# Two residual 3x3 convolutions on TensorE: high and low part of h in one tile, their seam rows copied by one transfer

## The chip, the cores and the metric

The kernel runs on one core of a Trainium2 chip. The time is the device time of one execution in microseconds (us). Engines are called as in the profile: PE is TensorE (PEld its weight loads), DVE VectorE, ACT ScalarE, POOL GpSimd, SP SyncE; SPq is the queue from which SP issues transfers (DMAs).

## What is computed

Layer 0 is a residual block on 16 images of 16 channels and 512 x 512 pixels. Layer 1 takes the difference of each pixel to its left neighbour, quantises it and fits a plane to each 8 x 8 block of the first image; this result is added to the left neighbour of every pixel in all 16 images.

```python
def _L0_conv_ref(x, w1, b1, w2, b2):
    out = _conv2d_same(x, w1, b1)
    out = jax.nn.relu(out)
    out = _conv2d_same(out, w2, b2)
    return out + x

def _L1_conv_ref(x):
    x_left = jnp.pad(x[..., :W - 1], ((0, 0), (0, 0), (0, 0), (1, 0)))
    xc = x - x_left
    In_max = jnp.abs(xc).max()
    x1 = part_quant1(xc, In_max, BIT, en=1)
    ...
    d = c.reshape(B, Wb, Hb, N, wl * wl).transpose(0, 1, 2, 4, 3)[0]
    ...
    return rr + x_left
```

Only the block fit of the first image enters `rr`, so the bulk of the work is the two convolutions of layer 0.

## The kernel before

**Tiling.** The 16 images go in 8 pairs. A step `s` (584 of them, 73 for each pair) takes 8 image rows x 16 channels on the 128 partitions, for both images of the pair, and moves on by 7 rows. Neighbouring steps share one row, whose 16 partitions alternate between the slices E and O; this is the seam. A 3x3 convolution of one step is 18 matmuls of 512 columns on PE: 2 images x 3 horizontal taps x 3 products (high weight by high data, high weight by low data, low weight by high data). High and low are the two parts of a float32 number split for TensorE's float32r type.

**Stages of a step.** SP loads x into `xt`; ACT makes `xh` and POOL `xl`; PE computes conv1 into the PSUM bank `P1`; ACT writes the high part of h = relu(conv1) into `hh` (`relu`, L706), and DVE the low part into `hl` (`low`, L986). Each of the two has a ring of HR = 4 slots. A step's h lacks its bottom row, which only the next step has in full; SP copies it, from the next step's slot into this one's, by transfers inside SBUF of 16 partitions x 1056 numbers: one for `hh`, one for `hl`. PE then computes conv2 from `hh` and `hl` into `P2`, DVE adds x (`y_of`, L968), POOL adds the layer 1 result (L618), SP stores. Before a convolution ACT seeds its PSUM bank from the other one (L683 for conv1, L699 for conv2).

**Order.** Every engine runs one loop over t, written by hand. PE does conv1 of step t and then conv2 of step t - 3 (LAG = 3), which waits on `h_split` (low part made) and on `seam_in` of its slot. SP does, in this order: the loads of x for step t + 2; load of the layer 1 result for step t - 3 (from step 219 on); the stores of step t - 5; `seams` of step t - 1; and the layer 1 transfers where due. So the seams that conv2 of step s needs are those of step s + 1, and stand in SP's iteration s + 2, behind the stores of step s - 3. SP waits in `store` for POOL's sum (`added`), and in `load_x` for `y_done`. The layer 1 work runs on DVE, ACT and POOL beside this between steps 16 and some 290. A second copy of the main stage (tag b) is skipped at run time.

Of the kernel before, what the change touches and what calls it, by code (L numbers as in the profile page):

```python
# [5 lines left out]
F32 = mybir.dt.float32  # L6
F32R = mybir.dt.float32r
# [19 lines left out]
TW = 16 + 2 * PITCH  # L27

LAG = 3
XR, HR, YR, OR, RR, DR = 7, 4, 3, 2, 3, 3  # L30
# [68 lines left out]
def uses(ring, s, of=lambda u: True):  # L99

    return sum(1 for u in range(s % ring, s + 1, ring) if of(STEPS[u]))
# [15 lines left out]
def only_if(eng, flag):  # L117

    return nullcontext() if flag is None else eng.If(eng.value_load(flag, min_val=0, max_val=1) != 0)
# [31 lines left out]
def build(nc, x, w1, b1, w2, b2, out):  # L151
    with ExitStack() as ctx:
        p = Program(nc, ctx)
        p.x, p.out = x, out
        p.y_scr = nc.dram_tensor("y_scratch", [2 * HELD, C, H, W], F32, kind="Internal").ap()
        p.d_scr = nc.dram_tensor("d_scratch", [C, H, W], F32, kind="Internal").ap()
        p.rr_scr = nc.dram_tensor("rr_scratch", [C, H, W], F32, kind="Internal").ap()
        p.ab_scr = nc.dram_tensor("ab_scratch", [2, H, W], BF16, kind="Internal").ap()
        p.g_scr = nc.dram_tensor("guess_scratch", [1, INNER], F32, kind="Internal").ap()
        p.stat_scr = nc.dram_tensor("stat_scratch", [H // 8, W // GW, STATS * 4], F32, kind="Internal").ap()  # L160


        p.wh = {(c, k, q): p.sb(f"w{c}h{k}{q}", [128, 3, 128], F32R) for c in (1, 2) for k in "nf" for q in (0, 1)}
        p.wl = {(c, k, q): p.sb(f"w{c}l{k}{q}", [128, 3, 128], F32R) for c in (1, 2) for k in "nf" for q in (0, 1)}
        p.keep = p.sb("keep", [128, 2])
        p.bias1 = p.sb("bias1", [128, 3])
        p.bias2 = p.sb("bias2", [128, 3])
        p.odd_only = p.sb("odd_only", [128, 1])
        p.even_only = p.sb("even_only", [128, 1])
        p.amax = p.sb("amax", [128, 1])  # L170
        p.scales = p.sb("scales", [128, 4])
        p.flag = p.sb("flag", [1, 1], I32)
        p.P1 = ctx.enter_context(nc.psum_tensor("P1", [128, 4, W], F32))
        p.P2 = ctx.enter_context(nc.psum_tensor("P2", [128, 4, W], F32))

        p.w1, p.b1, p.w2, p.b2 = w1, b1, w2, b2
        main_stage(p, "a", None)
        verdict_stage(p)
        main_stage(p, "b", p.flag[0:1, 0:1])
# [49 lines left out]
def main_stage(p, tag, flag):  # L229
# [6 lines left out]
    def sem(name):  # L236
        return p.sem(f"{name}_{tag}")

    def sb(name, shape, dt=F32):
        return p.sb(f"{name}_{tag}", shape, dt, stage)  # L240
# [2 lines left out]
    xt = sb("xt", [128, XR, 2, W])  # L243
    xh = sb("xh", [128, 2, TW], F32R)
    xl = sb("xl", [128, 2, TW], F32R)
    hh = sb("hh", [128, HR, TW], F32R)
    hl = sb("hl", [128, HR, TW], F32R)
    yt = sb("yt", [128, YR, 2, PITCH])
    diff = sb("diff", [128, DR, 2, W])
    ot = sb("ot", [128, OR, 2, W])  # L250
# [47 lines left out]
    h_high = sem("h_high")  # L298
    h_split = sem("h_split")
    seam_in = [sem(f"seam_in{i}") for i in range(HR)]  # L300
# [122 lines left out]
    def _(sp):  # L423
# [20 lines left out]

        def seams(u):
            i = (u.s - 1) % HR
            sp.wait_ge(h_high, u.s + 1)
            sp.dma_start(hh[u.top, i, 16:TW].bitcast(F32), hh[u.top, u.s % HR, 16:TW].bitcast(F32)
                         ).then_inc(seam_in[i], 16)
            sp.wait_ge(h_split, u.s + 1)  # L450
            sp.dma_start(hl[u.top, i, 16:TW].bitcast(F32), hl[u.top, u.s % HR, 16:TW].bitcast(F32)
                         ).then_inc(seam_in[i], 16)

        def store(u):
# [84 lines left out]
        with only_if(sp, flag):  # L539
# [13 lines left out]
            for t in range(N + LAG + 2):  # L553
# [10 lines left out]
                u = t - LAG  # L564
                if HELD * TILES <= u < N:
                    load_result(STEPS[u])
                u = t - LAG - 2
# [7 lines left out]
                if 1 <= t <= N and not STEPS[t - 1].first:  # L575
                    seams(STEPS[t - 1])
# [192 lines left out]
    @block.tensor  # L769
    def _(pe):  # L770
        def conv(P, bank, slot, high, low, c, u, done, seeded):
            kind = "f" if u.first else "n"
            if flag is None and u.s in (0, 1, 2, TILES):
                pe.wait_ge(w_ready, SETS.index((c, kind, u.q)) + 1)
            wh, wl = p.wh[c, kind, u.q], p.wl[c, kind, u.q]
            for i in range(2):
                if (c, u.s) in HALVES and i == 0:
                    pe.wait_ge(half_seeded, HALVES[c, u.s])
                else:
                    pe.wait_ge(seeded, u.s + 1)  # L780
                out = P[:, 2 * bank + i, :]
                for k in range(3):
                    at = 15 + i * PITCH + k
                    nc.tensor.matmul(out, wh[:, k, :], high[:, slot, at:at + W], start=False, stop=False,  # L784
                                     skip_group_check=True)
                    nc.tensor.matmul(out, wh[:, k, :], low[:, slot, at:at + W], start=False, stop=False,  # L786
                                     skip_group_check=True)
                    last = nc.tensor.matmul(out, wl[:, k, :], high[:, slot, at:at + W], start=False, stop=(k == 2),  # L788
                                            skip_group_check=True)
                if i:  # L790
                    last.then_inc(done, 1)
                elif (c, u.s + 1) in HALVES:
                    last.then_inc(half_done, 1)

        with only_if(pe, flag):
            if flag is None:
                pe.wait_ge(zeroed, 1)
                for i in range(4):
                    nc.tensor.matmul(P1[:, i, :], zero[:, 0:128], zero[:, :], start=True, stop=True).then_inc(bits_set, 1)
                    nc.tensor.matmul(P2[:, i, :], zero[:, 0:128], zero[:, :], start=True, stop=True).then_inc(bits_set, 1)  # L800
                for i in range(WARM):
                    nc.tensor.matmul(P2[0:INNER, i % 4, :], zero[:, 0:INNER], zero[:, :], start=True, stop=True
                                     ).then_inc(bits_set, 1)
            pe.wait_ge(edges, 1)
            for t in range(N + LAG):
                if t < N:
                    u = STEPS[t]
                    pe.wait_ge(x_split, t + 1)
                    conv(P1, t % 2, t % 2, xh, xl, 1, u, conv1_done, seed1)
                if t >= LAG:  # L810
                    s = t - LAG
                    u = STEPS[s]
                    pe.wait_ge(h_split, s + 1)
                    if not u.last:
                        pe.wait_ge(seam_in[s % HR], 32 * uses(HR, s, takes_seam))
                    conv(P2, s % 2, s % HR, hh, hl, 2, u, conv2_done, seed2)

    @block.vector
# [333 lines left out]
```

## Time and profile before

| | us |
|---|---|
| median of 3 runs | 4959.98 |
| lowest and highest run | 4958.66 and 4962.48 |
| profiled execution | 4954.55 |
| its span in the trace | 4952.6 |
| PE busy in it | 4915.0 (99%) |

In the rows below, a time is in us from the start of the span. A timeline row has the start, the duration, the engine, the line, the operation and the tiles that it writes and reads; square brackets at its end tell how long the engine was idle before it, and what released it ("issue": nothing that the profile shows). Matmuls overlap in the pipeline, so their pace is read from start to start or from their count in a stretch, and their duration (0.39 us) is longer than their pace. The time to landing of a transfer counts from the start of its issue.

### The profile page before, as it was taken

To read this page: it belongs to the slowest core of one execution; us is meant where nothing else is said; L and a number is where in the kernel's file an instruction comes from. 1 tells how busy PE (TensorE), PEld (TensorE's weight loads), DVE (VectorE), ACT (ScalarE), POOL (GpSimd) and SP (SyncE) were. 2 spreads that over 40 slices of the span, in tenths; PEclk is the share of its full clock that TensorE was granted. 3 is DMA by queue.
4 is the path that set the end of the run, shared out by engine and by line. 5 is a ranking of instruction groups with operands and counts; after the bars stand their busy time and mean duration, and the time that the engine had idled before them with its cause. 6 is when DMAs were issued, how large, how long until landed. Compare 5 with 4: busy or idle time off the path is not lost. (4 is left out here: it accounts for less than half of the span.)

```text
span 4952.6 us, 61268 instructions
## 1 busy us (share of the span) xinstructions
PE 4915.0 (99%) x21048; PEld 3967.9 (80%) x21048; DVE 4281.3 (86%) x3620; ACT 2636.5 (53%) x2488; POOL 2930.3 (59%) x1098
## 2 busy tenths in 40 slices
PE   8999999999999999999999999999999999999998
PEld 6888888888888888788888888888888888888886
DVE  5778888888888889999788888888888888888876
ACT  4555555555555555555555555555555555555553
POOL 2234444444444446777666666666666666666665
PEclk9999999999999999999999999999999999999999
DMA  4667766666666666777688888888888888888864
GB/s 123 170 169 193 184 178 159 166 162 167 157 165 160 165 157 177 186 190 185 189 255 253 260 260 259 258 254 260 259 259 253 258 260 259 253 260 259 259 171 130
DMA packets 675723, 1032.55 MB, mean 208 GB/s; under 512 B 207435, under 2 KB 272971, under 8 KB 675403
## 3 DMA queue, kind: packets, MB, share of 16 engines
q1 hardware_dynamic: 674434, 1028.45, 73.8%
q8 instruction: 171, 2.80, 0.2%
q14 instruction: 150, 1.22, 0.1%
q10 hardware_dynamic: 968, 0.08, 0.0%
HBM read 546.37 MB, written 403.88 MB: 192 GB/s over the span
## 5 line engine op out<-in xcount | busy, mean ns | idle before, releaser
L608 POOL TENSOR_TENSOR xl_a<-xt_a,xh_a 128x1024 fp32r<-128x1024 f32 x584 | 1424.9, 2440 | 1991.0 <-ACT xh_a L668 1978.0
L784 PE MATMUL P<-hh_a,w2hn 128*128 128x512 f32 x3456 | 1368.7, 396 | 4.6 <-issue 2.4
L788 PE MATMUL P<-hh_a,w2ln 128*128 128x512 f32 x3456 | 1369.8, 396 | 0.0
L784 PE MATMUL P<-xh_a,w1hn 128*128 128x512 f32 x3456 | 1363.4, 394 | 5.2 <-POOL xl_a L608 5.2
L786 PE MATMUL P<-xl_a,w1hn 128*128 128x512 f32 x3456 | 1365.8, 395 | 0.0
L786 PE MATMUL P<-hl_a,w2hn 128*128 128x512 f32 x3456 | 1365.5, 395 | 0.0
L788 PE MATMUL P<-xh_a,w1ln 128*128 128x512 f32 x3456 | 1362.6, 394 | 0.0
L976 DVE TENSOR_TENSOR diff_a<-yt_a 128x1024 f32<-128x1024 f32 x584 | 1314.8, 2251 | 5.2
L699 ACT ACTIVATE P<-P,bias,keep 128x1024 f32<-128x1024 f32 x573 | 674.8, 1178 | 1168.0 <-PE P L788 1168.0
L683 ACT ACTIVATE P<-P,bias,keep 128x1024 f32<-128x1024 f32 x573 | 674.4, 1177 | 1058.6 <-PE P L788 1037.1
L618 POOL TENSOR_TENSOR ot_a<-yt_a,rt_a 128x1024 f32<-128x1024 f32 x365 | 1200.4, 3289 | 16.2 <-DVE yt_a L968 15.3
L968 DVE TENSOR_TENSOR yt_a<-P,xt_a 128x1024 f32<-128x1024 f32 x584 | 713.9, 1222 | 500.9 <-ACT P L699 340.0
L986 DVE SCALAR_TENSOR_TENSOR hl_a<-P,hh_a 128x1024 fp32r<-128x1024 f32 x584 | 710.8, 1217 | 108.5 <-ACT hh_a L706 108.5
L784 PEld LDWEIGHTS P<-xh_a,w1hn 128*128 128x128 f32 x3456 | 653.1, 189 | 161.5 <-POOL xl_a L608 6.1
L784 PEld LDWEIGHTS P<-hh_a,w2hn 128*128 128x128 f32 x3456 | 651.5, 189 | 160.3 <-issue 6.3
L788 PEld LDWEIGHTS P<-hh_a,w2ln 128*128 128x128 f32 x3456 | 651.9, 189 | 158.2
L786 PEld LDWEIGHTS P<-hl_a,w2hn 128*128 128x128 f32 x3456 | 649.7, 188 | 157.0
L786 PEld LDWEIGHTS P<-xl_a,w1hn 128*128 128x128 f32 x3456 | 651.5, 189 | 151.9
L788 PEld LDWEIGHTS P<-xh_a,w1ln 128*128 128x128 f32 x3456 | 650.7, 188 | 151.8
L981 DVE TENSOR_REDUCE maxes_a<-diff_a 128x1 f32<-128x1024 f32 x584 | 705.4, 1208 | 0.0
L668 ACT ACTIVATE xh_a<-xt_a 128x1024 fp32r<-128x1024 f32 x584 | 612.9, 1050 | 15.0 <-DMA xt_a<-in_x 15.0
L706 ACT ACTIVATE hh_a<-P 128x1024 fp32r<-128x1024 f32 x584 | 594.6, 1018 | 3.0 <-PE P L788 3.0
(118 smaller groups left out, 1687.2 us busy)
## 6 DMA issues: line engine op xcount, KB each, us to landing
xt_a<-in_x SPq DMA_DIRECT2D x1168, 192.0 KB, 3.4
out<-ot_a SPq DMA_DIRECT2D x730, 192.0 KB, 2.7
fy_a<-y_scratch SPq DMA_DIRECT2D x96, 1024.0 KB, 5.7
out<-fy_a SPq DMA_DIRECT2D x96, 1024.0 KB, 5.4
y_scratch<-yt_a SPq DMA_DIRECT2D x438, 192.0 KB, 2.7
xt_a<-in_x SPq DMA_DIRECT2D x1168, 64.0 KB, 3.1
rt_a<-rr_scratch SPq DMA_DIRECT2D x365, 192.0 KB, 3.3
hh_a<-hh_a SPq DMA_DIRECT2D x576, 66.0 KB, 2.4
```

Source lines behind the costliest of these rows:

```text
L608: nc.gpsimd.tensor_tensor(out=data(xl, s % 2), in0=xt[:, s % XR, :, :], in1=data(xh, s % 2).bitcast(F32), op=ALU.subtract).then_inc(x_spli ...
L618: nc.gpsimd.tensor_tensor(out=ot[:, i, :, :], in0=yt[:, u.s % YR, :, 0:W], in1=r, op=ALU.add).then_inc(added, 1)
L668: nc.scalar.activation(data(xh, s % 2), xt[:, s % XR, :, :], ACT.Copy).then_inc(x_high, 1)
L683: nc.scalar.activation(bank(P1, u.s), bank(P1, u.s + 1), ACT.Identity, bias=p.bias1[:, kind:kind + 1], scale=0.0 if u.first else p.keep[:, ...
L699: nc.scalar.activation(bank(P2, u.s), bank(P2, u.s + 1), ACT.Identity, bias=p.bias2[:, kind:kind + 1], scale=0.0 if u.first else p.keep[:, ...
L784: nc.tensor.matmul(out, wh[:, k, :], high[:, slot, at:at + W], start=False, stop=False, skip_group_check=True)
L786: nc.tensor.matmul(out, wh[:, k, :], low[:, slot, at:at + W], start=False, stop=False, skip_group_check=True)
L788: last = nc.tensor.matmul(out, wl[:, k, :], high[:, slot, at:at + W], start=False, stop=(k == 2), skip_group_check=True)
L968: nc.vector.tensor_tensor(out=yt[:, i, :, 1:W + 1], in0=bank(P2, u.s), in1=xt[:, u.s % XR, :, :], op=ALU.add).then_inc(y_done, 1)
L976: nc.vector.tensor_tensor(out=diff[:, d, :, :], in0=yt[:, i, :, 1:W + 1], in1=yt[:, i, :, 0:W], op=ALU.subtract).then_inc(y_diff, 1)
L981: nc.vector.tensor_reduce(maxes[:, u.s:u.s + 1], diff[:, u.s % DR, :, :], op=ALU.max, axis=AX.XY, apply_absolute_value=True).then_inc(y_ma ...
L986: nc.vector.scalar_tensor_tensor(out=data(hl, s % HR), in0=bank(P1, s), scalar=0.0, in1=data(hh, s % HR).bitcast(F32), op0=ALU.max, op1=AL ...
```

## The change

The tiles `hh` and `hl` become one tile `h` with the two parts side by side in each slot; `hh` and `hl` are now views of it. The tile takes the same bytes as the two had. `seams` issues one transfer of 16 partitions x 2 x 1056 numbers where it issued two of 16 x 1056. The wait on `h_high` goes, the wait on `h_split` stays, and PE waits for 16 on `seam_in` per use in place of 32.

```diff
-    hh = sb("hh", [128, HR, TW], F32R)
-    hl = sb("hl", [128, HR, TW], F32R)
+    h = sb("h", [128, HR, 2, TW], F32R)
+    hh, hl = h[:, :, 0, :], h[:, :, 1, :]
...
             i = (u.s - 1) % HR
-            sp.wait_ge(h_high, u.s + 1)
-            sp.dma_start(hh[u.top, i, 16:TW].bitcast(F32), hh[u.top, u.s % HR, 16:TW].bitcast(F32)
-                         ).then_inc(seam_in[i], 16)
             sp.wait_ge(h_split, u.s + 1)
-            sp.dma_start(hl[u.top, i, 16:TW].bitcast(F32), hl[u.top, u.s % HR, 16:TW].bitcast(F32)
+            sp.dma_start(h[u.top, i, :, 16:TW].bitcast(F32), h[u.top, u.s % HR, :, 16:TW].bitcast(F32)
                          ).then_inc(seam_in[i], 16)
...
-                        pe.wait_ge(seam_in[s % HR], 32 * uses(HR, s, takes_seam))
+                        pe.wait_ge(seam_in[s % HR], 16 * uses(HR, s, takes_seam))
```

SP's queue at the start of the program, from the loads of x for step 4 (L430 to L432) over the first seam, that of step 1, to the seam of step 2. Before:

```order
L430 DMA xt_a<-in_x 96x1x512 x2
L431 DMA xt_a<-in_x 16x2x512
L432 DMA xt_a<-in_x 16x2x512
L448 DMA hh_a<-hh_a 16x1056 [waits h_high_a]
L451 DMA hl_a<-hl_a 16x1056 [waits h_split_a]
L430 DMA xt_a<-in_x 96x1x512 x2
L431 DMA xt_a<-in_x 16x2x512
L432 DMA xt_a<-in_x 16x2x512
L448 DMA hh_a<-hh_a 16x1056 [waits h_high_a]
L451 DMA hl_a<-hl_a 16x1056 [waits h_split_a]
```

The same place in the changed kernel:

```order
L430 DMA xt_a<-in_x 96x1x512 x2
L431 DMA xt_a<-in_x 16x2x512
L432 DMA xt_a<-in_x 16x2x512
L448 DMA h_a<-h_a 16x2x1056 [waits h_split_a]
L430 DMA xt_a<-in_x 96x1x512 x2
L431 DMA xt_a<-in_x 16x2x512
L432 DMA xt_a<-in_x 16x2x512
L448 DMA h_a<-h_a 16x2x1056 [waits h_split_a]
```

Nothing changes its place; each seam is one entry of the queue instead of two.

SP's queue in the middle of the program, from the layer 1 loads (L501 and L504 before, L498 and L501 after) and the loads of x for step 236 over the stores of step 229 to the seam of step 233. Before:

```order
L501 DMA cd_a<-d_scratch 128x8x128 [waits c_term2_a,c_raw_a,b_stored_a]
L504 DMA ca_a<-ab_scratch 128x8x128 x2
L430 DMA xt_a<-in_x 96x1x512 [waits y_done_a]
L430 DMA xt_a<-in_x 96x1x512
...
L458 DMA out<-ot_a 16x6x512 [waits added_a]
L458 DMA out<-ot_a 16x6x512
L458 DMA out<-ot_a 16x2x512
L448 DMA hh_a<-hh_a 16x1056 [waits h_high_a]
L451 DMA hl_a<-hl_a 16x1056 [waits h_split_a]
```

The same place in the changed kernel:

```order
L498 DMA cd_a<-d_scratch 128x8x128 [waits c_term2_a,c_raw_a,b_stored_a]
L501 DMA ca_a<-ab_scratch 128x8x128 x2
L430 DMA xt_a<-in_x 96x1x512 [waits y_done_a]
L430 DMA xt_a<-in_x 96x1x512
...
L455 DMA out<-ot_a 16x6x512 [waits added_a]
L455 DMA out<-ot_a 16x6x512
L455 DMA out<-ot_a 16x2x512
L448 DMA h_a<-h_a 16x2x1056 [waits h_split_a]
```

The seam still stands behind the stores, and these still behind their wait for POOL's sum (`added`).

## Rows read from the trace of the kernel before

**Rows 1.** The page, parts 1 and 2: busy time of engines, and TensorE's clock.

```profile
PE 4915.0 (99%) x21048; PEld 3967.9 (80%) x21048; DVE 4281.3 (86%) x3620; ACT 2636.5 (53%) x2488; POOL 2930.3 (59%) x1098
...
PEclk9999999999999999999999999999999999999999
```

**Rows 2.** Table of stretches for PE: stretch, length, busy (matmuls), clock, DMA share, GB/s.

```profile
1000.00:1050.00 50.00, 50.00 (x217) 1.00 0.60 155
1950.00:2000.00 50.00, 49.08 (x211) 1.00 0.74 188
2550.00:2600.00 50.00, 50.00 (x216) 1.00 0.89 272
```

**Rows 3.** The waits: who waited for whom, us in total, times, longest.

```profile
PE P L784 <- issue: 4.6, 3, 2.2
```

**Rows 4.** Timeline of SP and PE, first seam and first conv2.

```profile
36.20 0.57 SPq L448 DMA_DIRECT2D hh_a<-hh_a  x1
36.81 0.59 SPq L451 DMA_DIRECT2D hl_a<-hl_a  x1
...
40.08 0.47 PE L784 MATMUL P<-hh_a,w2hf 128*128 128x512 f32 x1 [2.17 <-issue]
```

**Rows 5.** The tile hl_a, stretch 36 to 37.5 us: that one transfer's landing.

```profile
DMA to landing us min/median/max: 3.2/3.2/3.2
```

**Rows 6.** Timeline, during and after conv2 of step 0, to conv2 of step 1.

```profile
40.17 2.43 POOL L608 TENSOR_TENSOR xl_a<-xt_a,xh_a 128x1024 fp32r<-128x1024 f32 x1 [8.31 <-ACT xh_a L668]
...
45.82 1.23 DVE L968 TENSOR_TENSOR yt_a<-P,xt_a 128x1024 f32<-128x1024 f32 x1 [2.45 <-ACT P L699]
...
46.96 2.57 DVE L1008 CAST w2hn<-fy_a 128x96 fp32r<-128x96 f32 x3
...
50.90 0.47 PE L784 MATMUL P<-hh_a,w2hn 128*128 128x512 f32 x1 [2.22 <-DVE w2ln L1014]
```

**Rows 7.** Timeline, stores and seam of SP ahead of conv2 of step 232.

```profile
1982.78 2.40 POOL L618 TENSOR_TENSOR ot_a<-yt_a,rt_a 128x1024 f32<-128x1024 f32 x1
...
1985.30 2.93 SPq L458 DMA_DIRECT2D out<-ot_a  x3
...
1988.87 0.59 SPq L451 DMA_DIRECT2D hl_a<-hl_a  x1
...
1991.41 0.47 PE L784 MATMUL P<-hh_a,w2hn 128*128 128x512 f32 x1 [0.93 <-issue]
```

**Rows 8.** Timeline, the same ahead of conv2 of step 239.

```profile
2043.32 2.39 POOL L618 TENSOR_TENSOR ot_a<-yt_a,rt_a 128x1024 f32<-128x1024 f32 x1
...
2046.15 2.50 SPq L458 DMA_DIRECT2D out<-ot_a  x3
...
2048.70 0.56 SPq L448 DMA_DIRECT2D hh_a<-hh_a  x1
...
2051.86 0.47 PE L784 MATMUL P<-hh_a,w2hn 128*128 128x512 f32 x1 [1.47 <-issue]
```

**Rows 9.** The page, part 6: size and median us to landing of transfers.

```profile
xt_a<-in_x SPq DMA_DIRECT2D x1168, 192.0 KB, 3.4
out<-ot_a SPq DMA_DIRECT2D x730, 192.0 KB, 2.7
...
hl_a<-hl_a SPq DMA_DIRECT2D x576, 66.0 KB, 2.5
```

**Rows 10.** Timeline of SP and PE in an ordinary step.

```profile
2504.20 0.59 SPq L451 DMA_DIRECT2D hl_a<-hl_a  x1
...
2505.26 0.40 PE L784 MATMUL P<-hh_a,w2hn 128*128 128x512 f32 x1
```

**Rows 11.** The waits of SP's queue for the low part.

```profile
SPq L451 <- DVE hl_a L986: 155.7, 116, 3.5
```

**Rows 12.** Groups of instructions: the same matmul of conv2 and of conv1.

```profile
L784 PE MATMUL P<-hh_a,w2hn 128*128 128x512 f32 x3456 | 1368.7, 396 | 4.6 <-issue 2.4 <-DVE w2ln L1014 2.2
...
L784 PE MATMUL P<-xh_a,w1hn 128*128 128x512 f32 x3456 | 1363.4, 394 | 5.2 <-POOL xl_a L608 5.2
```

## The prediction

> **What bounds the kernel now.** I read the page first. PE is busy in 4915.0 of 4952.6 us, and its granted clock is at the full level of 2.4 GHz in every slice [rows 1]. The table of stretches then says that this is a pace and not an artefact of long durations: PE starts 216 or 217 matmuls in 50 us, be the DMA engines busy to 0.60 or to 0.89 [rows 2]. That is 50 / 216 = 0.231 us per matmul (a little more, as those that straddle an edge are counted), and nothing but PE's own stream sets it. So a change outside PE can only act where PE stands idle. Next come the waits, for where that is: apart from waits for x in the first microseconds and one for a weight tile (below), PE waited 4.6 us for something that the profile calls issue, in three pieces [rows 3]. The stretch that holds one of the pieces starts 211 matmuls and not 216 [rows 2]. The change touches the copy of the seam row, so the question is which of these waits are waits for a seam.
>
> The timelines answer this. At 40.08 PE starts the first conv2 after 2.17 us of idle time [rows 4]. The low part's seam was issued at 36.81 and landed 3.2 us later, at 40.01 [rows 5]. This was the last thing that the matmul waited for. The two other pieces are at 1991.41 (0.93 us) and 2051.86 (1.47 us) [rows 7, 8]. In the first, the low part's seam went out at 1988.87, and 1988.87 + 2.5, the median landing of such a transfer [rows 9], is 1991.37. In the second, the low part's issue stood 0.60 us behind 2048.70, at 2049.30, and 2049.30 + 2.5 = 2051.80. All three pieces of "issue" therefore end 0.04 to 0.07 us after a low seam lands. Elsewhere the seam is early: in an ordinary step the low seam goes out at 2504.20 and lands at about 2506.7, while PE has begun a conv2 at 2505.26 without idle time [rows 10]. So it was not this seam's user, and the user starts one loop later, at 2505.26 + 36 x 0.231 = 2513.6. That leaves 6.9 us.
>
> **What the change removes and adds.** It takes away 576 issues on SP's queue, 0.59 us each and 340 us in all, and changes nothing on PE, ACT and DVE but the addresses of a slot. Nearly all of the 340 us are worth nothing, since SP does not set the end: it now arrives earlier at waits which it has anyway, such as 155.7 us for the low part [rows 11], and a seam that had 6.9 us to spare has more. The wait for the high part goes, but the wait for the low part stands behind it in the same queue and ends later, so no work behind the seams is held for longer than before. The high part now leaves later by its lead over the low part. PE needs both, so this costs nothing as long as the pair lands no later than the low part did. What PE can gain is one seam issue's distance at the three places where it waited.
>
> How late does the pair land? The trace has no transfer inside SBUF of 132 KB. The nearest rows: 66 KB inside SBUF land in 2.5 us and a store of 192 KB in 2.7 us, so 126 KB more cost 0.2 us there, and 66 KB more would cost 0.1 us. The other end is the load of x with 192 KB, 3.4 us [rows 9]. I take 2.6 us, since the store also starts from SBUF, and keep 2.5 to 3.4. The Trainium skill ("DMA: Bandwidth & Descriptors", "Anatomy of one DMA") has about 2.0 us fixed, plus the bytes at 436 GB/s, for a DMA of the GpSimd path; its slope would make the second 66 KB an estimated 0.15 us instead of my 0.1, and each of the three gains 0.05 us smaller.
>
> The low part's landing used to come 0.60 + 2.5 = 3.1 us after the start of the first issue. The pair's comes 2.6 us after it: 0.5 us earlier. The same page ("Issuing engines are not separate DMA queues") speaks against expecting much, since the sequencer time of starting a transfer is "usually small relative to the DMA itself"; here it is 0.6 beside 2.5 us, and by that rule alone the sum would be near zero.
>
> **First place, the start.** 0.57 + 0.04 us of issue go and the second 66 KB cost 0.1, so PE restarts 0.5 us earlier (0.2 to 0.7, the ends being a pair that lands 0.4 us slower than taken here, and one that lands as the high part alone). Does it keep this? Next late could be the low part of x for the following conv1; it was ready at 40.17 + 2.43 = 42.60 [rows 6], and 18 matmuls from 39.6 on end at 43.8. Then comes the 2.22 us wait for w2ln at 50.90 [rows 6]. This chain hangs on the same conv2: its end frees ACT's seed (L699), for which DVE's sum waits (45.82), and behind this on DVE stand the casts of the weights (46.96) that PE waits for (50.90). All of it moves by 0.5 us, and from there on PE runs on its own pace. The saving stays.
>
> **Second place, 1991.41.** Upstream of the seam SP saves 0.6 us per earlier step, but the stores in between are gated: POOL's sum ended at 1982.78 + 2.40 = 1985.18 and SP began to store at 1985.30 [rows 7]. So an earlier SP would win at most some 0.1 us there. The seams' first issue stands 0.60 us ahead of 1988.87, at 1988.27. Seam now at 1988.2, landing at 1988.2 + 2.6 = 1990.8 against 1991.37: 0.55 of the 0.93 us. **Third place, 2051.86.** POOL's sum ended at 2043.32 + 2.39 = 2045.71, SP began to store at 2046.15 [rows 8]. SP arrives 0.6 us earlier, after one saved issue or more, and is then held to about 2045.75: 0.4 us won. Seam at 2048.3, landing at 2050.9 against 2051.80: 0.9 of the 1.47 us. Together 1.45 us, with 0 and the whole of 0.93 + 1.47 = 2.4 as bounds. The lower one is not below zero by much, though the stores' long issues there (2.93 and 2.50 us for three) show a queue that can be held up in another way in another execution.
>
> **The sum.** 0.5 + 0.55 + 0.9 = 2.0 us less. Against the profiled execution this is 4954.55 - 2.0 = 4952.5, with a span of 4950.6. That execution lies 5.4 us under the median of the runs, so the median goes from 4960.0 to 4958.0. The three runs before lie 3.8 us apart. About 0.2%, 9.9 us, is what a measurement of this kernel can tell from no change, so the forecast is "same".
>
> **Rival 1: nothing is gained.** The three waits are waits for a seam, but the pair lands in 3.1 us or more, or the middle of the program falls otherwise in each execution, and new short waits take the place of the old. Time 4960. For it: the x loads' 3.4 us. Against it: the pair starts inside SBUF, like the 2.5 us rows.
>
> **Rival 2: slower, by a pair that lands late.** Mechanism: two pieces for each of 16 partitions in one transfer, taking longer than two transfers that overlap. Place: conv2 of the steps around 1900 to 2300 us, where PE has waited already. Point from which it decides: a landing of more than 3.1 us after the issue. Price: at 3.4 us, 0.3 us for each of the two places there and for a few steps beside them, 1 to 2 us in all, 4962. To be slower by 0.2% the pair would have to use up the 6.9 us of an ordinary step, that is to land after 3.1 + 6.9 = 10 us or more. No transfer class in rows 9 comes near this. How a transfer is spread over the DMA engines could do it; the Trainium skill (the same page, "Why a DMA increments its semaphore by 16 and not by 1") has the number of engines follow the outermost dimension, at most 16, and this is 16 partitions in the old and in the new form, so by that rule each engine only gets twice the bytes.
>
> **Rival 3: PE's pace moves with the layout.** A slot of `hh` is now two rows from the next and beside its `hl`. The one sign in the trace that h is read more slowly than x is 1368.7 against 1363.4 us for 3456 equal matmuls [rows 12], 5.3 us, and three such groups would make 16 us. If this came from where the slots lie, it could vanish (4942) or double (4974). Against it: the pace does not follow the load on SBUF [rows 2], the durations of matmuls are modelled, and conv2 has one wait more than conv1 to account for a difference. The image halves of a slot, at different places, take their turn in either layout.
>
> **How the numbers follow.** The forecast (a gain of 0.5 to 3 us) has 0.60, rival 1 has 0.22, rival 2 has 0.08 with 0.01 of it above 0.2%, and rival 3 has 0.10, split in two halves, of which nearly all lies outside 0.2%. Faster by over 0.2%: 0.05. Slower: 0.06. Within: 0.89. The range takes in the forecast, rivals 1 and 2 as far as 4962, and the spread of runs around a median: 4953 to 4963. Rival 3 stays outside.
>
> **What the next profile would show.** Right: one seam issue of 0.55 to 0.65 us per step in SP's queue; landing of the pair between 2.5 and 2.8 us as a median; first conv2 at 39.5 to 39.8 with about 1.6 us idle, and conv2 of step 1 at 50.4; still 216 or 217 matmuls in 50 us; PE's idle "issue" around 2000 us between 0 and 1.5 us in total; SP's wait for the low part grown by more than 100 us. Wrong: a pair that lands after more than 3.1 us, a conv2 group of matmuls whose mean differs from 396 ns by more than 1 ns, new waits of PE at L781 (the old L784) beyond 3 us, or a span that moved by more than 5 us.

## The result and the profile after

| | before | changed kernel |
|---|---|---|
| median of 4 runs, us | 4959.34 | 4930.47 |
| lowest and highest, us | 4958.66 and 4962.48 | 4928.53 and 4931.92 |
| span of the profiled execution, us | 4952.6 | 4926.6 |
| seam issues on SP's queue | 1152 | 576 |

The ratio of the times is 0.9943, with a 95% interval of 0.9931 to 0.9955. The changed kernel is 0.57% faster, clearly more than the 0.2% that a measurement can tell. The prediction said 4958.0 us, range 4953 to 4963, "same". It is wrong: 2 us less were forecast, and 29 came. The spans of the two profiled executions differ by 26.0 us; the other 3 us lie within the spread of the runs, 3.8 us before and 3.4 us after.

The waits of PE in the changed kernel (waiting instruction, releaser, us in total, times, longest):

```profile
PE P L781 <- issue: 4.6, 3, 1.8
```

The "issue" line answers to [rows 3] and has not moved: three pieces, 4.6 us. So the predicted gain did not come at all, and what did come is not in a wait: the others (for POOL, for w2ln) are within 0.2 us of what they were. The busy time of PE on the page, part 1, shows where it is:

```profile
PE 4889.5 (99%) x21048; PEld 3957.3 (80%) x21048; DVE 4272.7 (87%) x3620; ACT 2634.8 (53%) x2488; POOL 2929.5 (59%) x1098
```

The same 21048 matmuls keep PE busy for 25.5 us less than in [rows 1]; the span shrank by 26.0. PE itself got faster. Stretches of 50 us, as in [rows 2], show it barely; a stretch of 1000 us without any wait shows it well. Table of stretches for PE (stretch, length, busy and number of matmuls, clock, DMA share, GB/s), the kernel before:

```profile
3000.00:4000.00 1000.00, 1000.00 (x4290) 1.00 0.86 258
```

and the changed kernel:

```profile
3000.00:4000.00 1000.00, 1000.00 (x4313) 1.00 0.87 260
```

The clock is 1.00 of full speed in both, so it is not the clock. The exact pace comes from the timeline, from the start of conv1 of step 140 to that of step 180. Before:

```profile
1188.47 0.39 PE L784 MATMUL P<-xh_a,w1hn 128*128 128x512 f32 x1
...
1524.27 0.39 PE L784 MATMUL P<-xh_a,w1hn 128*128 128x512 f32 x1
```

The changed kernel:

```profile
1182.17 0.39 PE L781 MATMUL P<-xh_a,w1hn 128*128 128x512 f32 x1
...
1516.17 0.39 PE L781 MATMUL P<-xh_a,w1hn 128*128 128x512 f32 x1
```

That is 335.80 / 40 = 8.395 us per step before and 334.00 / 40 = 8.350 us after. Over 584 steps, 0.045 us each make 26.3 us, the whole of the span's change. The pace is strikingly steady: other sets of 40 steps, in the stages with and without layer 1 work, give 8.395 and 8.350 again. This is "pace" below.

Of the 0.045 us, conv2 has 0.032 (mean of the steps without a wait from 20 to 570, from first matmul to first matmul: 4.2070 to 4.1751 us) and conv1 0.013 (4.1882 to 4.1755), although nothing in conv1 was touched. The groups of matmuls, as in [rows 12], say the same more weakly, because their durations overlap:

```profile
L781 PE MATMUL P<-xh_a,w1hn 128*128 128x512 f32 x3456 | 1364.4, 395 | 5.4 <-POOL xl_a L605 5.4
...
L781 PE MATMUL P<-h_a,w2hn 128*128 128x512 f32 x3456 | 1356.4, 392 | 5.0 <-issue 2.7 <-DVE w2ln L1011 2.2
```

The x group rose by 1.0 us, while the h group fell by 12.3 and is now the faster of the two.

The seams, which the prediction was about. The page, part 6, to be held against [rows 9]:

```profile
h_a<-h_a SPq DMA_DIRECT2D x576, 132.0 KB, 3.3
```

The pair takes 3.3 us to land, not 2.6. That is past the 3.1 us from which on nothing is gained. The three places of [rows 4, 7, 8] in the timeline of the changed kernel:

```profile
36.09 0.65 SPq L448 DMA_DIRECT2D h_a<-h_a  x1
...
39.88 0.47 PE L781 MATMUL P<-h_a,w2hf 128*128 128x512 f32 x1 [1.81 <-issue]
```

```profile
1972.69 2.42 POOL L615 TENSOR_TENSOR ot_a<-yt_a,rt_a 128x1024 f32<-128x1024 f32 x1
...
1974.99 2.47 SPq L455 DMA_DIRECT2D out<-ot_a  x3
1977.51 0.66 SPq L448 DMA_DIRECT2D h_a<-h_a  x1
...
1981.10 0.47 PE L781 MATMUL P<-h_a,w2hn 128*128 128x512 f32 x1 [0.95 <-issue]
```

```profile
2036.28 1.88 SPq L455 DMA_DIRECT2D out<-ot_a  x3
2038.20 0.65 SPq L448 DMA_DIRECT2D h_a<-h_a  x1
...
2041.58 0.47 PE L781 MATMUL P<-h_a,w2hn 128*128 128x512 f32 x1 [1.79 <-issue]
```

The first pair landed 3.7 us after its issue, at 39.79 (the part alone took 3.2, [rows 5]):

```profile
DMA to landing us min/median/max: 3.7/3.7/3.7
```

The other two took 3.5 and 3.3 us, to 1981.01 and 2041.50. Each wait again ends 0.08 or 0.09 us after a landing, so these are waits for the seam as before. In size the first fell from 2.17 to 1.81 us, the second stayed (0.93 and 0.95), and the third grew from 1.47 to 1.79. SP's freed time went where it was expected to go, into a wait of its own; this answers to [rows 11]:

```profile
SPq L448 <- DVE h_a L983: 264.0, 214, 4.6
```

### The profile page after: what moved, and what is told of

Its sections match the earlier page's. It is cut to its first block and busy times, and to the rows that moved or that the text cites. A ratio compares the mean times of both kernels' runs of the same rounds, so it can differ in the third digit from the quotient of the medians.

```text
span 4926.6 us, 60692 instructions
## 1 busy us (share of the span) xinstructions
PE 4889.5 (99%) x21048; PEld 3957.3 (80%) x21048; DVE 4272.7 (87%) x3620; ACT 2634.8 (53%) x2488; POOL 2929.5 (59%) x1098
## 3 DMA queue, kind: packets, MB, share of 16 engines
q14 instruction: 144, 1.18, 0.1%
## 5 line engine op out<-in xcount | busy, mean ns | idle before, releaser
L783 PE MATMUL P<-h_a,w2hn 128*128 128x512 f32 x3456 | 1363.9, 395 | 0.0
L781 PE MATMUL P<-h_a,w2hn 128*128 128x512 f32 x3456 | 1356.4, 392 | 5.0 <-issue 2.7
L785 PE MATMUL P<-h_a,w2ln 128*128 128x512 f32 x3456 | 1359.4, 393 | 0.0
L983 DVE SCALAR_TENSOR_TENSOR h_a<-P,h_a 128x1024 fp32r<-128x1024 f32 x584 | 710.8, 1217 | 107.8 <-ACT h_a L703 107.8
L781 PEld LDWEIGHTS P<-h_a,w2hn 128*128 128x128 f32 x3456 | 647.3, 187 | 160.2 <-issue 6.3
L785 PEld LDWEIGHTS P<-h_a,w2ln 128*128 128x128 f32 x3456 | 650.6, 188 | 149.8
L783 PEld LDWEIGHTS P<-h_a,w2hn 128*128 128x128 f32 x3456 | 648.1, 188 | 150.9
L703 ACT ACTIVATE h_a<-P 128x1024 fp32r<-128x1024 f32 x584 | 594.0, 1017 | 2.9 <-PE P L785 2.9
```

The costliest lines, as they stand in the source:

```text
L983: nc.vector.scalar_tensor_tensor(out=data(hl, s % HR), in0=bank(P1, s), scalar=0.0, in1=data(hh, s % HR).bitcast(F32), op0=ALU.max, op1=AL ...
```

## The experiments

**Two theories for the faster pace.** Theory L: where h's slots lie in SBUF sets it. Theory T: fewer transfers, queue entries and semaphore increments set it. The change does both at once, so the first two runs do one each. In all tables a place is told as its remainder by 256 bytes.

**e1, the layout alone.** The two waits, the two transfers and PE's wait for 32 are as before.

```diff
-    hh = sb("hh", [128, HR, TW], F32R)
-    hl = sb("hl", [128, HR, TW], F32R)
+    h = sb("h", [128, HR, 2, TW], F32R)
+    hh, hl = h[:, :, 0, :], h[:, :, 1, :]
```

> The joined tile with the two old transfers (high part, then low part, each with its own wait; PE waits for 32). Theory L (the place of h's slots in SBUF sets PE's pace): the step pace is the 8.35 us of the changed kernel, time about 4931 us. Theory T (fewer transfers, queue entries and semaphore increments set it): the pace stays at 8.395 us, time about 4959 us.

Measured: 4934.31 us, ratio to before 0.9951 (0.9935 to 0.9968); pace 8.350 us.

```profile
3000.00:4000.00 1000.00, 1000.00 (x4313) 1.00 0.86 260
```

**e2, the transfer alone.** All high slots stand ahead of all low ones, so every address is the old one.

```diff
-    h = sb("h", [128, HR, 2, TW], F32R)
-    hh, hl = h[:, :, 0, :], h[:, :, 1, :]
+    h = sb("h", [128, 2, HR, TW], F32R)
+    hh, hl = h[:, 0, :, :], h[:, 1, :, :]
...
+            sp.dma_start(h[u.top, :, i, 16:TW].bitcast(F32), h[u.top, :, u.s % HR, 16:TW].bitcast(F32)
```

> One transfer for both parts, but all four high slots ahead of all four low slots, so that every slot has its old address. Theory L: the pace is the old 8.395 us per step, time 4959 to 4962 us (the pair lands 3.3 us after its issue, so the two waits near 2000 us don't shrink). Theory T: 8.35 us and about 4931 us.

Measured: 4957.58 us beside 4957.16 for the kernel before, ratio 0.9996 (0.9987 to 1.0006); pace 8.395 us.

```profile
3000.00:4000.00 1000.00, 1000.00 (x4290) 1.00 0.86 258
```

Theory L holds and T falls. The layout gives the whole pace, the single transfer gives nothing that can be told from no change: PE's waits for "issue" were 5.5 us in e2 and 4.5 us in e1. That e1 lies 3.8 us above the changed kernel is not pace: its profiled execution, 2.4 us longer, has one more wait of PE, 2.1 us for ACT's seed (L683).

**What about the place counts?** Theory R: the remainders of the slots by 256 bytes. Theory D: that high and low lie near each other. In the kernel before, slots are 4288 bytes apart, so four successive slots have four remainders (128, 64, 0, 192), and the low tile lies 17152 bytes on, a multiple of 256, so a low part always has the remainder of its high part. In the changed kernel it lies 192 further on. All weight tiles lie at 128; the two slots of x are at 128 and 64 (high), 0 and 192 (low). The following runs move h about. The tiles behind it in SBUF move along by the size of a gap, but the convolutions read none of these; in e1, e3, f1 and g4 their remainders stay as well.

**e3, separate tiles, slots 4352 bytes apart (a multiple of 256).**

```diff
-    hh = sb("hh", [128, HR, TW], F32R)
-    hl = sb("hl", [128, HR, TW], F32R)
+    hh = sb("hh", [128, HR, TW + 16], F32R)
+    hl = sb("hl", [128, HR, TW + 16], F32R)
```

> The kernel before with two separate tiles and two transfers, each slot 64 bytes longer, so that slots are 4352 bytes apart, a multiple of 256, and all begin at the same remainder. Theory L by remainder (the slots' address modulo a small power of two counts): the pace leaves 8.395 us, to either side by 0.02 us per step or more, and has no difference between the four slots. Theory L by distance (what counts is that high and low lie near each other): 8.395 us stays, 4959 us. Theory T: 8.395 us too.

Measured: pace 8.380 us, 4946.39 us in one run. The size expected for R (0.02 us) was missed by a little, and one part of its expectation failed: two kinds of slots remained, even ones with 4.168 us for conv2 and odd ones with 4.220. Slots 0 and 2 were now equal, and so were 1 and 3, while the kernel before has four different values. Even and odd steps still differ in their weight tiles, which all have one remainder, and in the slot of x that conv1 reads. In k2, m1 and m2 below both slots of x have one remainder and the weight tiles differ as ever, and even and odd steps take the same time. This points to x, although conv2 does not read it; no run tests it by itself.

**f1, the same remainders in a joined tile.**

```diff
-    h = sb("h", [128, HR, 2, TW], F32R)
+    h = sb("h", [128, HR, 2, TW + 16], F32R)
```

> The changed kernel (joined tile, one transfer) with each slot half 64 bytes longer: all eight high and low parts begin at the same remainder by 256 bytes, as in the run of separate tiles with slots 4352 bytes apart, but each high part lies beside its low part. Theory R (the remainder by 256 of the slots decides the pace): 8.380 us per step as in that run, about 4946 to 4949 us. Theory D (nearness of high and low decides): 8.350 us, about 4931 us.

Measured: pace 8.380 us, 4947.98 us, and conv2 at 4.168 and 4.220 us. High and low are now neighbours, and the pace is that of e3. Theory D falls.

**g4, every address moved by 256 bytes.**

```diff
+    sb("gap", [128, 64])
     hh = sb("hh", [128, HR, TW], F32R)
     hl = sb("hl", [128, HR, TW], F32R)
```

> The kernel before with a gap of 256 bytes ahead of both tiles, so that every remainder by 256 stays and every address of h changes. Theory R: 8.395 us per step exactly, 4957 us. If a larger remainder (512 and up) or the address itself counted: another pace.

Measured: pace 8.395 us, 4955.35 us beside 4953.78. The slots' conv2 times are those of the kernel before to 0.001 us (4.183, 4.226, 4.201 and 4.217).

**f2, f3 and f4: offset of low to high, and moves by 64 and by 32 bytes.**

```diff
# f2: e3 with a gap of 192 bytes between the tiles
+    sb("gap", [128, 48])
     hl = sb("hl", [128, HR, TW + 16], F32R)
# f3: e3 with a gap of 64 bytes ahead of both
+    sb("gap", [128, 16])
     hh = sb("hh", [128, HR, TW + 16], F32R)
# f4: the changed kernel with a gap of 32 bytes ahead of h
+    sb("gap", [128, 8])
     h = sb("h", [128, HR, 2, TW], F32R)
```

> Separate tiles, slots 4352 bytes apart, two transfers, and a gap of 192 bytes ahead of the low tile, so that a low part lies 192 bytes on from its high part by remainder, as in the changed kernel, while all slots of one kind are alike. Theory R: the pace leaves 8.380 us; if the offset of low to high is what the changed kernel gained by, it comes to between 8.33 and 8.36 us per step, time 4920 to 4940 us. Theory D: 8.380 us or 8.395 us, since high and low are 17 KB apart.

> Separate tiles, slots 4352 bytes apart, two transfers, and a gap of 64 bytes ahead of both tiles: high and low keep the same remainder as one another, but both another one than before (192 in place of 128). Theory R, by h's own remainder: the pace leaves 8.380 us by 0.01 us or more per step. Theory R, only by the offset between low and high: 8.380 us stays, about 4946 us. Theory D: 8.380 us stays too.

> The changed kernel with its joined tile moved by 32 bytes, all else alike. If only the remainder in steps of 64 bytes counts, or only offsets inside h: 8.350 us per step, 4931 us. If the place inside 64 bytes counts too: another pace, by 0.01 us or more per step.

Measured: f2 8.373 us (4942.99 us), f3 8.413 us (4966.24), f4 8.377 us (4945.60). Each is a pace of its own; a move of 32 bytes (f4) already counts. f2 lies outside what was expected, so the offset of 192 alone does not bring the changed kernel's pace. f3 is the slowest layout of all and slower than the kernel before, with no wait and no instruction added.

**g1, g2 and g3: the kernel before with 128, 64 and 192 bytes between its tiles.**

```diff
     hh = sb("hh", [128, HR, TW], F32R)
+    sb("gap", [128, 32])   # g1; 16 in g2, 48 in g3
     hl = sb("hl", [128, HR, TW], F32R)
```

> The kernel before with a gap of 128 bytes between its two tiles of h, nothing else. Theory R (remainders by 256 bytes of a slot's high and low part decide the pace): another pace than 8.395 us per step, different by 0.01 us or more, to a side that isn't known; the four slots get four new pairs of remainders. Theory D (nearness): 8.395 us.

> The same with a gap of 64 bytes. Theory R: a third pace. Theory D: 8.395 us.

> The same with a gap of 192 bytes, which gives each low part the offset to its high part, by remainder, that it has in the changed kernel, with high slots at four remainders instead of two. Theory R: if the offset of low to high is the greater part of the gain, 8.36 to 8.38 us per step, time 4935 to 4950 us. Theory D: 8.395 us and 4957 us.

Measured: 8.378, 8.365 and 8.358 us per step (4945.29, 4938.56 and 4932.93 us in one run each, beside 4953.78). One line that adds a gap of 192 bytes gives 0.037 of the 0.045 us, a little more than was expected of it (8.36 to 8.38). All nine layouts of h with the x tiles and the weights in place:

| low minus high, by 256 | pace, us per step |
|---|---|
| 0 | 8.395 (before, e2, g4), 8.380 (e3, f1), 8.413 (f3) |
| 64 | 8.365 (g2) |
| 128 | 8.378 (g1) |
| 192 | 8.350 (changed kernel, e1), 8.358 (g3), 8.373 (f2), 8.377 (f4) |

Equal remainders of high and low are the slow case here: the best of them (8.380) is slower than all six others, though than g1 (8.378) by 0.002 us only. The kernel before had just this. It is a tendency of these nine and no rule: with other places of the weights (m2 below) an offset of 192 gives 8.387.

**e4, the x tiles joined in the same way.**

```diff
-    xh = sb("xh", [128, 2, TW], F32R)
-    xl = sb("xl", [128, 2, TW], F32R)
+    xx = sb("xx", [128, 2, 2, TW], F32R)
+    xh, xl = xx[:, :, 0, :], xx[:, :, 1, :]
```

> The changed kernel with xh and xl joined in the same way (slots of the high and low part of x side by side; no transfer exists for them). Theory L: conv1 changes its pace too, by up to the 0.045 us per step that conv2's layout gave, so between 4905 and 4931 us, or slower by as much. Theory T: 8.35 us and 4931 us as they are.

Measured: 4936.47 us, ratio to before 0.9956 (0.9940 to 0.9973); pace 8.360 us. The place of x counts, but this one is 0.010 us slower than the changed kernel's. Joining is not a merit in itself; x's low part already had an offset of 128.

**A test of the explanation: build the best layout from slot times.** Each layout gave conv2 times for single slots. For (high, low) at (0, 192) they were the shortest: 4.157 us in odd steps of the changed kernel and 4.158 us in even steps of g3. At (128, 64) even steps took 4.192 us in the changed kernel and in f2 but 4.175 in g3, and odd ones 4.204; at equal remainders it was 4.168 to 4.227. k1 puts all slots of h at (0, 192), and k2 those of x too; k3 is the changed kernel again.

```diff
# k1
-    h = sb("h", [128, HR, 2, TW], F32R)
-    hh, hl = h[:, :, 0, :], h[:, :, 1, :]
+    sb("gap", [128, 32])
+    h = sb("h", [128, HR, 2 * TW + 32], F32R)
+    hh, hl = h[:, :, 0:TW], h[:, :, TW:2 * TW]
...
+            both = h[u.top, :, 0:2 * TW].rearrange("p r (k w) -> p r k w", k=2)[:, :, :, 16:TW]
+            sp.dma_start(both[:, i].bitcast(F32), both[:, u.s % HR].bitcast(F32)
# k2, besides: the gap goes ahead of the x tiles
-    xh = sb("xh", [128, 2, TW], F32R)
-    xl = sb("xl", [128, 2, TW], F32R)
+    sb("gapx", [128, 32])
+    xx = sb("xx", [128, 2, 2 * TW + 32], F32R)
+    xh, xl = xx[:, :, 0:TW], xx[:, :, TW:2 * TW]
```

> The changed kernel with every slot of h at remainder 0 (high) and 192 (low) by 256 bytes; one transfer as before. If times of single slots carry over from one layout to another: the two best pairs seen were both at 0 and 192, 4.156 us per conv2 in odd steps (changed kernel) and 4.158 us in even ones (the 192 byte gap), so 4.157 + 4.177 = 8.335 us per step, 584 x 0.015 = 9 us under the changed kernel, about 4922 us. If they don't carry over: anywhere between 8.34 and 8.42 us.

> The same, and the two slots of xh and xl at 0 and 192 as well. If the rule for h holds for x: conv1 comes from 4.177 to about 4.157 us too, 8.315 us per step, about 4911 us. If the earlier run with x joined (8.360 us, two slots at 128/64 and 0/192) is the better guide: conv1 about 4.172 us, 8.33 us per step, 4920 us.

> The changed kernel as it is: 8.350 us per step, 4930 us, as the yardstick of this call.

| | median, us | ratio to before (95% interval) | pace, us |
|---|---|---|---|
| before, run beside them | 4960.62 | | |
| k3, the changed kernel | 4931.40 | 0.9944 (0.9927 to 0.9960) | 8.350 |
| k1, h at (0, 192) | 4920.34 | 0.9922 (0.9906 to 0.9939) | 8.333 |
| k2, x and h at (0, 192) | 4913.72 | 0.9909 (0.9892 to 0.9925) | 8.320 |

k1 was forecast at 8.335 us and about 4922 us, and its conv2 took 4.157 or 4.158 us in every slot. So the time of the pair (0, 192) carried over. Slot times do not carry over in general, as (128, 64) in g3 shows. k2 came between its two expectations (8.315 and 8.33). It is the fastest version of this study, 17.7 us below the changed kernel and 46.9 us below the kernel before. Its matmuls in the 1000 us stretch:

```profile
3000.00:4000.00 1000.00, 1000.00 (x4329) 1.00 0.87 261
```

**k4, m1 and m2: the weights.** PE also reads its weights from SBUF, so their place may matter too. They lay at remainder 128 so far. k4 moves them by 64 bytes in the kernel before; m1 and m2 move them in k2, by 64 and by 128. Every data tile keeps its remainder.

```diff
+        p.sb("gap_w", [128, 16])   # k4 and m1; 32 in m2
         p.wh = {...
...
+        p.sb("gap_k", [128, 48])   # k4 and m1; 32 in m2
         p.keep = p.sb("keep", [128, 2])
```

> The kernel before with all weight tiles moved by 64 bytes and every data tile kept at its remainder by 256. If only the data's remainders count (high against low): 8.395 us per step, 4957 us. If the weight loads meet the data reads at the same remainder: another pace by 0.01 us or more per step.

> The kernel with all x and h slots at remainders 0 and 192, and all weight tiles moved by 64 bytes, from remainder 128 to 192. If the pace of this layout rests on high against low alone: 8.320 us per step, about 4914 us. If the weights' remainder counts: another pace by 0.005 us or more, to either side.

> The same with the weight tiles moved by 128 bytes, from remainder 128 to 0, where the high parts lie. High against low alone: 8.320 us, about 4914 us. If weights at the remainder of the data that they meet cost time: slower than 8.320 us, up to 8.40 us, 4960 us.

Measured: k4 8.388 us (4950.09 us in one run beside 4960.62), another pace, though by 0.007 us and not the 0.01 named. m1: 8.347 us, 4931.33 us, ratio to before 0.9946 (0.9929 to 0.9962). m2: 8.387 us, 4951.92 us, ratio 0.9989 (0.9980 to 0.9999).

So high against low alone does not set the pace; the weights' remainder counts as much. With weights at the remainder of the high parts (m2) PE loses 0.067 us per step against k2, more than the whole change had gained. In each of m1 and m2 both convolutions took the same time in all slots, 4.173 us and 4.193 us; in k2 it was 4.160 us.

**Single matmuls.** The trace of the kernel before has each matmul's start to the ns. From start to start they take 225 to 242 ns, and from about step 120 on each place of the four-step pattern repeats to 2 ns in 99.8% of all cases, so this is no noise. conv1 of steps 4 and 6 reads the same slot of x and the same weights, and comes behind conv2 from different slots of h. Most of the first 13 of its 18 matmuls differ between the two, one of them by 12 ns, and the last five agree to 1 ns. What a matmul costs therefore depends on its own operands and on what ran before it, back into the previous convolution. This is how conv1's time could move when only h did; which access meets which is not shown.

## Why the prediction was wrong, point by point

**PE's own stream sets the end, and nothing outside it can act on the pace.** Right as far as it went. The pace is the same in all stages, and 340 us of freed queue time were worth nothing, as e2 shows. But from "nothing outside acts on it" I went on as if PE's stream had stayed the same. It hadn't: the operands of conv2, half of all that PE streams, got new addresses.

**The step that failed: rival 3, "PE's pace moves with the layout".** It got a chance of 0.10, half of it to either side, and a price of at most 16 us from [rows 12]. What came was 26.3 us from just this mechanism. Both arguments against it were unsound. That the pace does not follow the load on SBUF by other engines [rows 2] says nothing about collisions within PE's own reads, of which every step has the same. That "the image halves take their turn in either layout" would hold if each access counted by itself. What the runs show instead is that it matters how the high part, the low part and the weights lie to one another (g1 to g3, k4, m1, m2), and within an image half this changed. The price was too small because it was taken as the excess of h over x, as if x were free of the effect; k2 shows that x had its share as well.

**The trace of before held a sign that I did not use.** Equal work took unequal time, by slot. Timeline of the kernel before, conv2 from a slot with remainder 64, and conv2 from one with remainder 128, each with the start of the next conv1:

```profile
1192.65 0.40 PE L784 MATMUL P<-hh_a,w2hn 128*128 128x512 f32 x1
...
1196.88 0.40 PE L784 MATMUL P<-xh_a,w1hn 128*128 128x512 f32 x1
...
1217.87 0.40 PE L784 MATMUL P<-hh_a,w2hn 128*128 128x512 f32 x1
...
1222.05 0.39 PE L784 MATMUL P<-xh_a,w1hn 128*128 128x512 f32 x1
```

4.23 and 4.18 us for 18 matmuls. The pattern repeats every four steps, the length of h's ring. In k2 it is gone: 4.160 us in all four slots.

If the shortest of the four (4.183 us) had been taken for all slots, that would have given 584 x (4.207 - 4.183) = 14 us, and the longest (4.226) 11 us of loss; a range that allowed for the layout would have had to hold both, and even this is half of what came.

**The three waits are waits for a seam.** Right. All three were there again and ended 0.08 to 0.09 us after the pair's landing. One reading beside it was off: the seam of the ordinary step [rows 10] landed after 3.2 us and not after the median 2.5, which leaves 6.2 us and not 6.9.

**The pair lands in 2.6 us.** Wrong: 3.3 us as a median, 3.7, 3.5 and 3.3 at the three places. The bounds were 2.5 and 3.4; the value should have been taken from the other end. The estimate from the Trainium skill ("DMA: Bandwidth & Descriptors", "Anatomy of one DMA"), 0.15 us for the second 66 KB, was also far too small against the 0.8 us measured, and here the measurement decides. That a store of 192 KB lands in 2.7 us did not tell; it is spread over 96 partitions and the pair over 16, and whether this is the reason was not tried.

**The sum of 0.5 + 0.55 + 0.9 us.** Came to 0.36 - 0.02 - 0.32, which is nothing. At the start the wait is 0.36 us shorter, and the first conv2 0.20 us earlier. For this part rival 1 was right. Against the moment when PE came free (its start less its idle time), SP began the seam 0.43 us earlier than before at the second place (1980.15 - 1977.51 = 2.64 us ahead, against 1990.48 - 1988.27 = 2.21), where I had allowed 0.1, and 0.1 us later at the third (1.59 against 1.69), where I had counted on 0.4.

The prediction had read both places as stores held by POOL's sum, and the trace of before does not bear this out. At the third place the row ahead of the stores is

```profile
2044.93 1.18 SPq L443 DMA_DIRECT2D rt_a<-rr_scratch  x2
```

It ends at 2046.11, 0.04 us ahead of the stores at 2046.15, which is the distance of issues that follow one another, while the sum had ended at 2045.71. So SP was busy with its own queue until then, two loads of x ahead of it having taken 4.00 us (from 2039.48), and the 0.4 us had no base. At the second place the same load ends at 1984.07 + 1.18 = 1985.25 and the stores begin at 1985.30; there the sum's end (1985.18) and the queue's lie too close to tell them apart. Rival 2 (a pair later than 3.1 us) holds as a mechanism, with a price of some tenths of a us.

**Signs named beforehand.** The issue of a seam takes 0.65 us, and SP's wait for the low part grew by 108 us: both as forecast. The first conv2 came at 39.88 and conv2 of step 1 at 50.66, where 39.5 to 39.8 and 50.4 had been named. "Still 216 or 217 matmuls in 50 us" was too coarse a sign: 50 us hold a gain of one matmul. "A conv2 group of matmuls whose mean differs from 396 ns by more than 1 ns" struck, at 392, and so did the other signs of being wrong but one, new waits of PE beyond 3 us: the pair landed after 3.3 us, and the span moved by 26.0.

## What to carry to other kernels

When a change moves an operand of a saturated PE in SBUF, the addresses are part of the change: note each operand's remainder by 256 bytes before and after, and give the pace a term of its own. The runs give no rule for which remainders are best, so this term is found by trial. To find such an effect, measure start to start over many matmuls (or count them in a long stretch without waits), and look for equal work with unequal times by ring slot. A gap tile of 64 to 192 bytes is a one-line trial; here a gap alone took 0.4% off the kernel before (g3), and a wrong one of 128 bytes ahead of the weights cost the best version 0.8% (m2 against k2).

## What the runs showed of the hardware that was not expected

PE's pace for 512-column float32r matmuls, with a weight load for each, depended on the remainders by 256 bytes of high part, low part and weights: 8.320 us (k2) to 8.413 us (f3) for 36 matmuls, that is 231.1 to 233.7 ns for one, at full clock and without a wait. The time of one matmul followed from what ran before it and not from its own operands alone (225 to 242 ns in the kernel before). A shift of h by 256 bytes changed nothing (g4), one by 32 bytes did (f4, 0.027 us per step). The Trainium skill ("TensorE: Matmul & The Clock Gate", "Back-to-back issue gap") gives about 216 ns for an isolated gap at 512 columns and about 131 ns for a sustained stream of weight loads and matmuls. Even the best layout here is 15 ns above the first, so the traces, with float32r, agree with neither. What in the chip collides, the reads of successive matmuls or a weight load with a running one, stays open: m1 and m2 show only that weights and data count together. Not tried were the places of the weights in steps other than 64 bytes, nor a remainder for each of the taps.

The other surprise is the transfer: 16 partitions with two pieces of 4224 bytes each land 0.8 us later than 16 with one. Whether this is due to the number of pieces or to the bytes per partition was not tried.
